# Linear attention's key-value sums with the operands of the matmul exchanged

## The diff under test

The values become the loaded operand (33 columns, or 97 with 64 zero columns ahead of them, so that heads n and n+4 share a bank) and the key features are streamed, 512 columns per head: eight matmuls. Distance 16 and the plain keys go through eight matmuls of 64 columns into `pQ`, once per iteration, and VectorE adds that to `xacc` in SBUF; the values themselves are added to `vacc` by VectorE. At the end the sums are transposed once. The projection, the norms and the features move one to three steps later.

```diff
+        vpad, vacc, xacc = t("vpad", [P, HM, 64 + V1]), t("vacc", [P, HM * V1]), t("xacc", [64 + V1, C])
+        v1 = vpad[:, :, 64:64 + V1]
...
-                def key_sums(first, last):
-
-                    for c in range(first, last):
-                        if c < QUADS:
-                            mm = pe.matmul(chunk(c), KF[:, c * P:(c + 1) * P], v1[:, c // 4, :], start=False, stop=False, skip_group_check=True)
...
+                def weights(h):
+
+                    return (V1, v1[:, h, :]) if h < 4 else (ROWS, vpad[:, h, :])
+
+                def key_sums(h):
+
+                    rows, values = weights(h)
+                    return pe.matmul(pK[h % 4][0:rows, :], values, KF[:, h * MAIN:(h + 1) * MAIN], start=False, stop=False,
+                                     skip_group_check=True)
+
+                def side_sums():
+
+                    for n in range(4):
+                        for h in (n + 4, n):
+                            rows, values = weights(h)
+                            mm = pe.matmul(side[0:rows, :, n, :], values, rest[:, :, h, :], start=h >= 4, stop=h < 4, skip_group_check=True)
+                    mm.then_inc(s_side, 1)
...
-                        if n == 6:
+                        if n == 8:
                             gated(pe, "pe", s_xt, i + 1)
                             for c in range(2):
                                 mm = pe.matmul(pQ[:, :], xT[:, c, :], wqkv[:, c, 0:2 * C], start=c == 0, stop=c == 1)
                             mm.then_inc(s_q, 1)
-                        if n == 9:
+                        if n == 11:
...
-                        if n < 20:
-                            sums_left(i, n)
-                        if n >= 24:
-                            sums_begun(i, n)
...
+                        if n in (0, 1, 3, 5):
+                            keys_left((0, 1, 3, 5).index(n))
+                        if n in (26, 27, 28, 29):
+                            if n == 26:
+                                gated(pe, "pe", s_v, i + 1)
+                            gated(pe, "pe", s_kf, i * 5 + (6 if n < 28 else 7))
+                            key_sums(n - 26)
+                        if n == 31:
+                            gated(pe, "pe", s_kf, i * 5 + 10)
+                            gated(pe, "pe", s_kl, i + 2)
+                            side_sums()
...
-                    if n == 10:
+                    if n == 12:
                         dve.wait_ge(s_q, i * 2 + 4)
...
-                    if n == 17:
+                    if n == 18:
                         dve.wait_ge(s_rt, i + 2)
...
+                    if n == 21:
+                        ch.link(dve.tensor_tensor(vacc[:, :].rearrange("p (h e) -> p h e", h=HM), vacc[:, :].rearrange("p (h e) -> p h e", h=HM),
+                                                  v1, ALU.add))
-                    if n in (22, 23, 25, 26):
+                    if n in (24, 25, 27, 28):
...
+                def side_added(i):
+
+                    dve.wait_ge(s_side, i + 1)
+                    gated(dve, "dve", s_sum, i + 1)
+                    dve.tensor_tensor(xacc[:, :], xacc[:, :], pQ[0:ROWS, 0:C], ALU.add).then_inc(s_sum, 1)
```

More of the change, by code:

```diff
@@ L892, in gather_and_sum @@
         nrm, rt = t("nrm", [P, 2, HM]), t("rt", [P, 2 * HM])
-        kn, v1, KF, qn = t("kn", [P, HM, DM]), t("v1", [P, HM, V1]), t("KF", [P, FEAT]), t("qn", [P, C])
-        zero = t("zero", [P, 512])
+        kn, KF, qn = t("kn", [P, HM, DM]), t("KF", [P, FEAT]), t("qn", [P, C])
+        vpad, vacc, xacc = t("vpad", [P, HM, 64 + V1]), t("vacc", [P, HM * V1]), t("xacc", [64 + V1, C])
+        v1 = vpad[:, :, 64:64 + V1]
         ps = [pb(f"g_ps{n}", [P, C + H], ctx) for n in range(NB)]
@@ L898, in gather_and_sum @@
         doubled = pQ[:, :].rearrange("p (h d) -> p h d", h=HM)
-        numbers = pb("g_numbers", [P, P], ctx)
+        numbers = pb("g_numbers", [P, 512], ctx)
         pK = [pb(f"g_pK{n}", [P, 512], ctx) for n in range(4)]
@@ L905, in gather_and_sum @@
                                     "query", "query_stored", "keys_doubled", "values", "features", "linear", "kv", "zero", "kv_init")]
[L907 to L918, removed]
+        s_side, s_sum, s_kc, s_kt, s_vs = [sem("k_" + n) for n in ("side", "side_added", "sums_copied", "sums_T", "values_summed")]
+        ROWS = 64 + V1
+        side = pQ[0:ROWS, 0:C].rearrange("p (s n i) -> p s n i", s=2, n=4)
+        rest = KF[:, HM * MAIN:FEAT].rearrange("p (s h i) -> p s h i", s=2, h=HM)
+        kvT = KF[0:ROWS, 0:4 * MAIN].rearrange("p (n f) -> p n f", n=4)
         with nc.Block() as block:
@@ L963, in _ @@
                             act.copy(xT[:, :, :], pT[:, :, :]).then_inc(s_xt, 1)
-                        if n == 14:
+                        if n == 16:
                             act.wait_ge(s_n2, i + 1)
                             act.activation(rt[:, :], nrm[:, :, :].rearrange("p a h -> p (a h)"), ACT.Sqrt).then_inc(s_rt, 1)
-                        if n == 21:
+                        if n == 22:
                             act.wait_ge(s_kn, i + 1)
@@ L982, in _ @@
                 pe.sem_inc(s_mm, RING)
-                pe.wait_ge(s_zr, 3)
+                pe.wait_ge(s_zr, 4)
                 for bank in pK:
-                    mm = pe.matmul(bank[:, :], zero[:, 0:P], zero[:, :], start=True, stop=False, skip_group_check=True)
+                    mm = pe.matmul(bank[:, :], KF[:, 0:P], KF[:, 0:512], start=True, stop=False, skip_group_check=True)
                 mm.then_inc(s_end, 1)
@@ L992, in _ @@
                 pe.sem_inc(s_kl, 1)
+                pe.sem_inc(s_sum, 1)
                 def sum_rows(at, turn, n):
@@ L1002, in sum_rows @@
                     pe.matmul(ps[n % NB][:, :], OH[:, m, :], GS[:, m, :], start=True, stop=True).then_inc(s_mm, 1)
-                def key_sums(first, last):
-                    for c in range(first, last):
-                        if c < QUADS:
-                            mm = pe.matmul(chunk(c), KF[:, c * P:(c + 1) * P], v1[:, c // 4, :], start=False, stop=False, skip_group_check=True)
[L1009 to L1025, removed]
-                        mm.then_inc(s_kv, 1)
[L1028 to L1035, removed]
+                def weights(h):
+                    return (V1, v1[:, h, :]) if h < 4 else (ROWS, vpad[:, h, :])
@@ L1037, in _, with keys_left @@
+                def keys_left(n):
+                    mm = key_sums(4 + n)
+                    if n == 3:
+                        mm.then_inc(s_kv, 1)
                 with pe.Fori(0, TOK) as i:
@@ L1041, in _ @@
                             pe.wait_ge(s_xs, i + 1)
-                            gated(pe, "pe", s_kf, i * 5 + 5)
+                            gated(pe, "pe", s_sum, i + 1)
                             for c in range(2):
@@ L1055, in _ @@
                             mm.then_inc(s_q, 1)
-                        if n < 20:
-                            sums_left(i, n)
-                        if n >= 24:
-                            sums_begun(i, n)
-                for n in range(20):
-                    sums_left(TOK, n)
+                        if n in (0, 1, 3, 5):
[9 more added lines that the diff above has]
+                            side_sums()
+                for n in range(4):
+                    keys_left(n)
+                for n in range(4):
+                    pe.wait_ge(s_kc, n + 1)
+                    for c in range(4):
+                        mm = pe.transpose(pK[n][:, c * P:c * P + ROWS], kvT[:, n, c * P:(c + 1) * P], ident[0:ROWS, 0:ROWS])
+                    mm.then_inc(s_kt, 1)
+                pe.wait_ge(s_sum, TOK + 1)
+                for g in range(2):
+                    pe.transpose(pQ[:, g * P:g * P + ROWS], xacc[:, g * P:(g + 1) * P], ident[0:ROWS, 0:ROWS]).then_inc(s_kt, 1)
+                pe.wait_ge(s_vs, 1)
+                pe.matmul(numbers[:, 0:HM * V1], ones[:, :], vacc[:, :], start=True, stop=True).then_inc(s_kt, 1)
                 with pe.Fori(0, TAIL) as i:
@@ L1068, in _ @@
                 ch = Count(dve, s_dve)
-                dve.memset(zero[:, :], 0.0).then_inc(s_zr, 1)
                 dve.memset(KF[:, :], 0.0).then_inc(s_zr, 1)
-                dve.memset(v1[:, :, :], 0.0).then_inc(s_zr, 1)
+                dve.memset(vpad[:, :, :], 0.0).then_inc(s_zr, 1)
+                dve.memset(vacc[:, :], 0.0).then_inc(s_zr, 1)
+                dve.memset(xacc[:, :], 0.0).then_inc(s_zr, 1)
                 dve.memset(acc[:, :, :], 0.0).then_inc(s_z, 1)
-                dve.tensor_copy(numbers[:, :], iota[:, :]).then_inc(s_z, 1)
+                dve.tensor_copy(numbers[:, 0:P], iota[:, :]).then_inc(s_z, 1)
                 dve.wait_ge(s_z, 2)
                 dve.sem_inc(s_add, NB)
-                match = lambda at, half: match_half(dve, s_mm, s_oh, OH, GS, numbers[:, :], T, H, at, half)
+                match = lambda at, half: match_half(dve, s_mm, s_oh, OH, GS, numbers[:, 0:P], T, H, at, half)
```

(46 more changed lines are left out.)

## The computation

```python
kn = _normalize(k) * scale                       # 8 heads of 32
v1 = jnp.concatenate([ones, v], axis=-1)         # 8 heads of 33
kv_mod = jnp.einsum('bhni,bhnj,bhne->bhije', kn, kn, vN)   # vN = v1 / N
kv     = jnp.einsum('bhnd,bhne->bhde', kn, vN)
vsum   = jnp.sum(vN, axis=-2)
# beside it, for each edge: out = segment_sum(z[src] * alpha, dst)
```

## Where the time went without the edit

| | us |
|---|---|
| measured, median of 3 (lowest to highest) | 6943.73 (6932.7 to 6944.03) |
| profiled execution, its own time | 6937.22 |
| its span | 6935.5 |
| TensorE busy / GpSimd busy / VectorE busy | 5434.1 / 3707.9 / 3833.3 |
| window 1000 to 2950 us of the first gather: GpSimd's gathers busy | 1288.0 |

### One profiled run, no edit

How to read it: one execution, slowest core, us unless ns; L and a number is a source line. 1 busy time by engine, 2 the same in 40 slices (tenths; PEclk the granted TensorE clock), 3 DMA queues, 4 the chain that set the end, 5 groups by cost and what they waited for, 6 DMA issues and landing times. The chain is left out here.

```text
span 6935.5 us, 136817 instructions
## 1 busy us (share of the span) xinstructions
PE 5434.1 (78%) x31788; PEld 4303.1 (62%) x31788; DVE 3833.3 (55%) x7200; ACT 3075.5 (44%) x7368; POOL 3707.9 (53%) x3773
## 2 busy tenths in 40 slices
PE   4566288888888888886555888888888885999999
PEld 2455166666666666663544566666666654888888
DVE  5689656555555555555776665566566554222222
ACT  4233144444444444443553555555555552333333
POOL 3554366666666666662765777777777770000000
PEclk8778577777777777768667999999999987999999
DMA  5333133333333333333442333343333332000000
GB/s 195 90 111 119 43 95 99 92 97 98 95 97 96 97 97 95 97 96 65 161 147 86 114 114 114 113 115 114 113 115 114 113 112 83 6 6 6 6 6 5
DMA packets 292084, 630.93 MB, mean 91 GB/s; under 512 B 80543, under 2 KB 159146, under 8 KB 291915
## 3 DMA queue, kind: packets, MB, share of 16 engines
q0 software_dynamic: 162080, 431.46, 21.9%
q1 hardware_dynamic: 116698, 196.26, 8.6%
q10 hardware_dynamic: 13264, 2.76, 0.6%
HBM read 582.80 MB, written 47.42 MB: 91 GB/s over the span
## 5 line engine op out<-in xcount | busy, mean ns | idle before, releaser
L856 POOL DMA_INDIRECT g_row<-ztab,g_idx x1616 | 1540.4, 953 | 658.4 <-issue 481.0
L856 POOL DMA_INDIRECT w_row<-ztab,w_idx x1616 | 1535.4, 950 | 486.2 <-issue 430.6
L1002 PE MATMUL g_ps<-g_scaled,g_onehot 128*128 128x258 f32 x3232 | 1492.7, 555 | 356.7 <-DVE acc L1087 238.0
L1292 PE MATMUL w_ps<-w_scaled,w_onehot 128*128 128x257 f32 x3232 | 1122.9, 440 | 354.5 <-ACT w_scaled L1224 236.1
L1224 ACT ACTIVATE w_scaled<-w_row,ex 128x256 f32<-128x256 f32 x1616 | 815.3, 509 | 885.8 <-DMA w_row<-ztab,w_idx 882.9
L1087 DVE TENSOR_TENSOR acc<-acc,g_ps 128x258 f32 x1616 | 683.1, 423 | 935.1 <-PE g_ps L1002 808.8
L1368 DVE TENSOR_TENSOR acc<-acc,w_ps 128x257 f32 x1616 | 681.9, 422 | 766.3 <-PE w_ps L1292 692.9
L948 ACT ACTIVATE g_scaled<-g_row,ex 128x128 f32<-128x128 f32 x3232 | 985.8, 389 | 124.1 <-DMA g_row<-ztab,g_idx 95.9
L1002 PEld LDWEIGHTS g_ps<-g_scaled,g_onehot 128*128 128x128 f32 x3232 | 667.9, 255 | 515.8 <-ACT g_scaled L948 349.1
L1292 PEld LDWEIGHTS w_ps<-w_scaled,w_onehot 128*128 128x128 f32 x3232 | 528.3, 202 | 682.6 <-ACT w_scaled L1224 541.8
L1008 PEld LDWEIGHTS g_pK<-g_v,g_KF 128*128 128x128 f32 x3178 | 772.4, 270 | 198.0 <-issue 58.8
(11 more groups left out here) (376 smaller groups left out, 6836.4 us busy)
## 6 DMA issues: line engine op xcount, KB each, us to landing
l_loa<-src_lo_d SPq DMA_DIRECT2D x100, 512.0 KB
l_lob<-src_lo_d SPq DMA_DIRECT2D x100, 512.0 KB
g_row<-ztab,g_idx POOLq DMA_INDIRECT x1616, 2.8
w_row<-ztab,w_idx POOLq DMA_INDIRECT x1616, 2.8
xtab<-acc SPq DMA_DIRECT2D x1, 6400.0 KB, 28.2
ztab<-zs SPq DMA_DIRECT2D x50, 128.0 KB, 1.7
g_x<-xtab SPq DMA_DIRECT2D x50, 128.0 KB
ztab<-z_zs SPq DMA_DIRECT2D x50, 128.0 KB, 1.7
```

Of the source, the lines that this page charges most:

```text
L856: pool.indirect_dma_start(G[n][:, :], None, ztab, bass.IndirectOffsetOnAxis(ap=idx[:, slot, first + n:first + n + 1], axis=0)).then_inc(s_ ...
L1002: pe.matmul(ps[n % NB][:, :], OH[:, m, :], GS[:, m, :], start=True, stop=True).then_inc(s_mm, 1)
L1292: pe.matmul(ps[n % NB][:, :], OH[:, m, :], GS[:, m, :], start=True, stop=True).then_inc(s_mm, 1)
```

## Measured

Run time went down by 2.2%.

The changed kernel took 6784.74 us (four runs, 6780.38 to 6788.91) against 6940.06 us before: a ratio of 0.9777, interval 0.976 to 0.9794, 155 us less. That lies inside the stated range, 70 us above the stated time.

What follows compares the result with a forecast made beforehand. GpSimd's issue rate was the floor, 39.9 us per first-gather iteration, with TensorE's slow stretches setting the pace above it. From 46.2 to about 41.5 us, 4.7 x 49 = 230 us less gave 6715 us, range 6640 to 6850.

Steps and rivals of the forecast that it cites:

- the sum: First gather: from 46.2 to about 41.5 us per iteration, 4.7 x 49 = 230 us less, giving 6715 us.
- GpSimd's own issue rate is the floor: First gather: issuing 32 row gathers needs 39.9 us per iteration, so at most 6.1 x 49 = 301 us can go.
- TensorE's half-clock stretches set the pace above it: First gather: TensorE's slow stretches hold back ScalarE, so GpSimd waits 6.1 us per iteration for freed row buffers.
- the 39.9 us stated: First gather: GpSimd's time to issue 32 row gathers, at 953 ns plus 0.29 us each.
- the 512-column runs bring the clock back: First gather: runs placed in the half-clock stretch should make it short; a row sum takes 0.70 against 1.21 us.
- the key work shrinks from 15 to 10 us: TensorE per iteration: eight runs and eight side matmuls, some 10 us, replace 33-column sums of about 15 us.
- the 0.94 us stated: First gather, TensorE: time of one 512-column run at full clock, 1.88 / 2 us.
- The 0.3 us for a side matmul: First gather, TensorE: estimated time of each of the eight added 64-column side matmuls.
- The 5 us for the longer end of the stage: End of the first-gather stage: its longer end was to cost some 5 us.
- GpSimd would be nearly at its own limit, 41.5 us per iteration: First gather: about 41.5 us per iteration expected, 4.7 x 49 = 230 us less, 6715 us.
- The strongest way to slower: Rows 12 to 26: TensorE idles, stays at half clock through the runs; 52 us per iteration, 7230 us; slower overall 0.06.

## Looking back

### Why the prediction held in its range, and which of its steps missed

**The main cause.** The change brought 155 us (6940 to 6785 us) by two parts, each of which was also timed alone. The exchange of the operands, with every other step left in its old place, took 84 us off (6845.43 us). The later places of projection, norms and features, with the 33-column sums kept, took 104 us off (6835.19 us). The two add up to 188 us, 33 us more than they bring together. The exchange alone raised TensorE's granted clock over the window from 0.74 to 0.84 and shortened the row sums' records from 557 to 499 ns; it also made the matmuls of the key sums shorter, from 589.5 / 38.9 = 15.2 to 443.6 / 40.5 = 11.0 us per iteration. How its 84 us divide between the clock and the smaller work is not shown. That a higher clock pays by itself was shown by added work: two matmuls of zero weights with 512 streamed columns per iteration, put into the otherwise unchanged kernel, raised the clock to 0.90 and took 178.5 us off.

**The time fell into the range partly by luck.** The prediction stated 230 us less and gave all of it to the exchange. The exchange alone brought 84 us, less than half of that, and 6845.43 us lies at the upper end of the range of 6640 to 6850. The other 71 us came with the later steps, for which the sum had no term.

**That GpSimd's own issue rate is the floor: right. That TensorE's half-clock stretches set the pace above it: half of it.** The prediction put the most that could go at 301 us. The kernel before with the later steps and the two zero-weight matmuls took 6646.0 us, 297 us less, at 40.5 us per iteration against the 39.9 us stated. The floor was real. But the later steps alone took 104 us off while the clock only rose from 0.74 to 0.77, so where the steps stand set the pace too.

**That the 512-column runs bring the clock back: right, though their length is not what does it.** In the iteration shown, the clock was 0.50 when the first run began and 1.00 within 4 us. But with each run cut into four matmuls of 128 columns the kernel took 6780.78 us at the same clock of 0.84. In the kernel before, TensorE was busy for 2.00 of 2.00 us, stretch after stretch, with row sums and 33-column sums behind 128x128 loads, and the clock stayed at 0.50. The Trainium skill, TensorE: Matmul & The Clock Gate, section "What's actually happening", says that the throttled state is the default and that activity releases it. The trace agrees for the rise behind the runs; for the kernel before, where a TensorE without a gap stayed at 0.50, the measurement decides.

**That the key work shrinks from 15 to 10 us: a little too low.** The runs took 375.5 / 41.7 = 9.0 us of TensorE and the side sums 90.9 / 41.7 = 2.2 us per iteration, 11.2 us together, partly at half clock: a run took 1.92 us there and 1.02 to 1.05 us at full clock, against the 0.94 us stated. The 0.3 us for a side matmul was right, 2.16 / 8 = 0.27 us. The 5 us for the longer end of the stage cannot be seen: the last row gather was issued 155.6 us earlier, and 49 x (46.2 - 43.2) = 147 us of that are in the iterations.

**The later steps were left out of the sum: this step missed.** They were worth 104 us alone. With them TensorE's waits for VectorE fell from 4.7 to 2.6 us per iteration while those for ScalarE rose from 1.7 to 3.2 us, and GpSimd's waits for ScalarE fell from 6.2 to 5.1 us: the 2.7 us at the copy of its indices went, those at the gathers rose from 3.5 to 5.1 us. Which of these carried the 104 us is not shown.

**That GpSimd would be nearly at its own limit, 41.5 us per iteration: this is the step that failed, by 43.2 - 41.5 = 1.7 us or 83 us in 49 iterations.** The forecast of 230 us less became 155. Two things hold it, and GpSimd has one wait for each. First, the eight runs and the side sums stand crowded in twelve steps, a burst. From row sum 26 to row sum 0 TensorE needs 11.1 us, entering at half clock; the variant that keeps 33-column sums spread over the steps and has its clock raised by zero-weight matmuls needs 7.6 us, and its iteration is 40.5 us in place of 43.2 us. An estimated 1.6 us of these 3.5 us is the half clock at the entry, the rest the burst's own work. Behind the burst stand the transposes of step 2, for which ScalarE waits in its order: 9.8 us per iteration against 5.6 us in that variant. In the iteration shown ScalarE stood for 10.01 us there and GpSimd then for 2.58 us. Second, VectorE's block of norms: with 1.00 us of it taken away the kernel took 6713.63 us, 71 us less. That the burst is a cause is read from these timelines and from three edits that left it alone and gained nothing: two runs behind it moved into later steps, 6791.76 us, with ScalarE's wait still 10.0 us; ScalarE's own stops placed later, 6776.57 us; the norms spread over steps, 6835.17 us. No run spread the burst itself, so its share of the 83 us stays open.

**The strongest way to slower: half of it came true.** TensorE did go idle, 2.68 us behind the norms, and did run at 0.50 for 16 us of the iteration shown. But the runs ended that state instead of being caught in it, and in those thin steps, which have only row sums, the row sums at about 1.24 us each between row 15 and row 26 just keep GpSimd's pace of 1.25 us. So half clock cost little there: raising the window's clock to 0.89 by moving two runs into these steps changed nothing. It cost something where TensorE had more to do than that pace allows, as at the entry of the burst. On the fall itself, the Trainium skill, TensorE: Matmul & The Clock Gate, section "A second HAM failure mode: psum-queue depth-cycling", tells of a kernel whose short pauses between groups of matmuls made the clock swing. The trace agrees: with the norms spread, no wait of TensorE was over 1.1 us, and the clock still fell to 0.50 in the iteration looked at and was 0.85 over the window.

### What to carry to other kernels

Price the granted clock stretch by stretch, and ask of each half-clock stretch whether TensorE has more to do there than the pacing engine allows; here only that time came back. In this kernel 33-column sums behind full weight loads kept TensorE fully busy at half clock, and exchanging the operands, or even adding streamed work that does nothing, raised the clock. When a diff also moves steps of a software pipeline, the move is a change of its own and belongs in the sum. Where one engine works in order, ask what a burst on another engine puts between it and the thing it waits for.

### What the runs showed of the hardware

Adding work made a kernel faster: two 512-column matmuls with zero weights per iteration, 98 in all, brought 178.5 us, and 297 us together with the later steps. TensorE stood at a granted clock of 0.50 for some 20 us at a time while it was busy without a gap, with 258-column row sums and 33-column float32 sums behind 128x128 loads; with 128-column pieces behind 33- or 97-column loads the window's clock was 0.84, the same as with 512 columns. Spreading a 2.7 us pause of TensorE into pauses of at most 1.1 us did not keep the clock up: it was 0.85 over the window, against 0.84.
